# The third layer's causal attention, with queries and keys rotated in transposed form

### What does this kernel compute?

```python
def _L2_attn_ref(x, Wq, Wk, Wv, Wo):
    ...
    def _apply_rope(x, cos, sin):
        x1 = x[..., 0::2]
        x2 = x[..., 1::2]
        rx1 = x1 * cos - x2 * sin
        rx2 = x1 * sin + x2 * cos
        return jnp.stack([rx1, rx2], axis=-1).reshape(x.shape)
    ...
    q = split_heads(x @ Wq)
    k = split_heads(x @ Wk)
    v = split_heads(x @ Wv)
    q = _apply_rope(q, cos, sin)
    k = _apply_rope(k, cos, sin)
    scale = 1.0 / np.sqrt(HD)
    scores = jnp.einsum('bhqd,bhkd->bhqk', q, k) * scale
    causal = jnp.triu(jnp.ones((s, s), dtype=bool), k=1)
    scores = jnp.where(causal[None, None], NEG_INF, scores)
    attn = jax.nn.softmax(scores, axis=-1)
    ctx = jnp.einsum('bhqk,bhkd->bhqd', attn, v)
    ctx = ctx.transpose(0, 2, 1, 3)
    ...
    return ctx @ Wo
```

### What was edited?

The layer gets a function of its own. Six things differ:

- The weights of q and k are now the stationary operand and the transposed x the moving one, so that q and k come out with the head's 128 features on the partitions and the tokens along the free axis. The 32 transposes of q and k per tile are gone. Each of the 64 matmuls is 128 columns wide, where there were 16 of 512.
- The rotation works on that layout: VectorE multiplies by the cosine out of PSUM, ScalarE copies the two halves of the partitions out of PSUM crosswise, VectorE multiplies these by the signed sine and adds. GpSimd has no part in it.
- Scores, transposed probabilities and value products are 64x64 blocks for each sequence: 32 matmuls of 64 columns for each of the three, where there were 16, 8 (transposes) and 16 of 128 columns. The transpose of the probabilities is a matmul with the identity as the moving operand. The spreading over a zeroed tile is gone; ScalarE copies the result out.
- The softmax subtracts the row's maximum on VectorE and then takes one exp and one tanh over all heads, instead of 32 small activations with a bias. VectorE also does the final division.
- The loop's turn spans more tiles at once (x is transposed one turn ahead, the norm is done one turn behind), and more turns stand outside the loop.
- v is projected in three parts placed between the other steps.

```diff
+                def project_turned(out, w, g):
+                    for h in range(HG):
+                        cols = slice((g * HG + h) * HD, (g * HG + h + 1) * HD)
+                        for c in range(DC):
+                            last = nc.tensor.matmul(out[:, h * P:(h + 1) * P], w[:, c, cols], xT[:, c, :],
+                                                    start=c == 0, stop=c == DC - 1)
+                    return last
...
+                    if has(at, 0):
+                        pe.wait_ge(q_ready, i + 1)
+                        pe.wait_ge(k_ready, i + 1)
+                        if has(at, -1):
+                            pe.wait_ge(o_ready, G * i)
+                        for h in range(H):
+                            for seq in HALVES:
+                                last = nc.tensor.matmul(area_d[seq, h * SEQ:(h + 1) * SEQ], qT[:, h, seq], kT[:, h, seq],
+                                                        start=True, stop=True)
+                        last.then_inc(s_made, 1)
+                    if has(at, 1):
+                        pe.wait_ge(xT_ready, i + 2)
...
+                        project_turned(area_a, wq, 0).then_inc(q_made, 1)
...
+                        project_turned(area_b, wq, 1).then_inc(q_made, 1)
...
+                        for g in range(G):
+                            pe.wait_ge(q_swapped, G * i + G + g + 1)
+                            project_turned(of_q_and_k[g], wk, g).then_inc(k_made, 1)
+                    if has(at, 0):
+                        pe.wait_ge(v_ready, G * i + G)
+                        pe.wait_ge(p_ready, i + 1)
+                    if has(at, 1):
...
+                        project_values(0, (0,))
+                    if has(at, 0):
+                        for h in range(H):
+                            for seq in HALVES:
+                                last = nc.tensor.matmul(area_d[seq, h * SEQ:(h + 1) * SEQ], s[seq, h, :], core.ident[seq, seq],
+                                                        start=True, stop=True)
+                        last.then_inc(pT_made, 1)
+                    if has(at, 1):
+                        project_values(0, (1,)).then_inc(v_made, 1)
+                    if has(at, 0):
+                        pe.wait_ge(pT_ready, i + 1)
+                        if has(at, 1):
+                            pe.wait_ge(k_swapped, G * i + G + 1)
+                        for g in range(G):
+                            for h in range(HG):
+                                for n, seq in enumerate(HALVES):
+                                    last = nc.tensor.matmul(of_o[g][:, n * BANK + h * SEQ:n * BANK + (h + 1) * SEQ],
+                                                            v[parity][seq, g * HG + h, :], pT[seq, g * HG + h, :],
+                                                            start=True, stop=True)
+                            last.then_inc(o_made, 1)
+                    if has(at, 1):
+                        pe.wait_ge(v_ready, G * i + G + 1)
+                        project_values(1, (0, 1)).then_inc(v_made, 1)
+                        pe.wait_ge(k_swapped, G * i + 2 * G)
+                    if has(at, 0):
...
+                        pe.wait_ge(o_ready, G * i + 1)
+                        output(0)
+                    if has(at, 2):
+                        pe.wait_ge(xc_ready, i + 3)
...
+                        last.then_inc(xT_made, 1)
+                    if has(at, 0):
+                        pe.wait_ge(o_ready, G * i + 2)
+                        output(1).then_inc(y_made, 1)
...
+                def swap(scaled, n, dst, src, swapped):
+                    act.wait_ge(scaled, n)
+                    nc.scalar.copy(flat(dst[LOWER]), src[UPPER, :])
+                    nc.scalar.copy(flat(dst[UPPER]), src[LOWER, :]).then_inc(swapped, 1)
```

More of the change, by code:

```diff
@@ L551, in latent_attention @@
+        latent_attention(core)
+    else:
+        rotary_attention(core)
 def latent_attention(core):
@@ L894, in turn, with rotary_attention, flat, group @@
                         norm.dve(core, dve, i - 1, i - 1, y)
+                turns(dve, turn)
+def rotary_attention(core):
+    nc, dram = core.nc, core.dram
+    H, HD, G, HG = 16, 128, 2, 8
+    HR = HD // 2
+    WIDE = 2 * BANK
+    SCALE = HD ** -0.5
+    LOWER, UPPER = slice(0, SEQ), slice(SEQ, P)
+    HALVES = (LOWER, UPPER)
+    with Stage(core, "l2a") as st:
+        wq, wk, wv = (st.sb(n, [P, DC, H * HD]) for n in ("wq", "wk", "wv"))
+        wo = st.sb("wo", [P, H, D])
+        cosT, sinT = st.sb("cosT", [HD, P]), st.sb("sinT", [HD, P])
+        mask, keep = st.sb("mask", [P, SEQ]), st.sb("keep", [P, SEQ])
+        xc, xT = st.sb("xc", [P, D]), st.sb("xT", [P, DC, P])
+        q_cos, q_sin, k_cos, k_sin = ([st.sb(f"{n}{g}", [HD, HG, P]) for g in range(G)] for n in ("q_cos", "q_sin", "k_cos", "k_sin"))
+        qT, kT = st.sb("qT", [HD, H, P]), st.sb("kT", [HD, H, P])
+        v = [st.sb(f"v{n}", [P, H, HD]) for n in range(2)]
+        s, e = st.sb("s", [P, H, SEQ]), st.sb("e", [P, H, SEQ])
+        top, total, inv = (st.sb(n, [P, H]) for n in ("top", "total", "inv"))
+        pT, oT = st.sb("pT", [P, H, SEQ]), st.sb("oT", [HD, H, P])
+        norm = Norm(st)
+        (wq_loaded, wk_loaded, wv_loaded, wo_loaded, tables_loaded, xc_ready, xT_made, xT_ready) = st.signals(
+            "wq_loaded wk_loaded wv_loaded wo_loaded tables_loaded xc_ready xT_made xT_ready")
+        (q_made, q_scaled, q_swapped, q_ready, k_made, k_scaled, k_swapped, k_ready, v_made, v_ready) = st.signals(
+            "q_made q_scaled q_swapped q_ready k_made k_scaled k_swapped k_ready v_made v_ready")
+        (s_made, shifted, tanh_done, p_ready, pT_made, pT_ready, o_made, o_ready, y_made) = st.signals(
+            "s_made shifted tanh_done p_ready pT_made pT_ready o_made o_ready y_made")
+        area_a, area_b = core.lower[:, :WIDE], core.lower[:, WIDE:]
+        area_c, area_d = core.upper[:, :WIDE], core.upper[:, WIDE:]
+        y, xT_psum = area_b[:, :D], area_b[:, BANK:BANK + D]
+        of_q_and_k = (area_a, area_b)
+        of_o = (area_a, area_d)
+        def flat(x):
+            return x.rearrange("p h n -> p (h n)")
+        def group(x, g):
+            return x[:, g * HG:(g + 1) * HG, :]
+        def turns(engine, turn):
+            for i in range(-2, 1):
+                turn(i, i % 2, i)
+            with engine.Fori(0, 6) as n:
+                turn(2 * n + 1, 1, None)
+                turn(2 * n + 2, 0, None)
+            for i in range(13, TILES + 1):
+                turn(i, i % 2, i)
+        def has(at, ahead):
+            return at is None or 0 <= at + ahead < TILES
+        with nc.Block() as block:
+            @block.sync
+            def _(sp):
+                sp.dma_start(wq[:], chunked(dram["L2_attn_Wq"], H * HD)).then_inc(wq_loaded, 16)
+                for dst, src in ((cosT, "l2a_cosT"), (sinT, "l2a_sinT"), (mask, "causal_add_64"), (keep, "causal_mul_64")):
+                    sp.dma_start(dst[:], dram[src]).then_inc(tables_loaded, 16)
+                sp.dma_start(wk[:], chunked(dram["L2_attn_Wk"], H * HD)).then_inc(wk_loaded, 16)
+                sp.dma_start(wv[:], chunked(dram["L2_attn_Wv"], H * HD)).then_inc(wv_loaded, 16)
+                sp.dma_start(wo[:], chunked(dram["L2_attn_Wo"], D)).then_inc(wo_loaded, 16)
+            @block.tensor
+            def _(pe):
+                def project_turned(out, w, g):
[5 more added lines that the diff above has]
+                    return last
+                def project_values(g, banks):
+                    for b in banks:
+                        at = g * WIDE + b * BANK
+                        for c in range(DC):
+                            last = nc.tensor.matmul(area_c[:, b * BANK:(b + 1) * BANK], xT[:, c, :], wv[:, c, at:at + BANK],
+                                                    start=c == 0, stop=c == DC - 1)
+                    return last
+                def output(g):
+                    for h in range(g * HG, (g + 1) * HG):
+                        last = nc.tensor.matmul(y, oT[:, h, :], wo[:, h, :], start=h == 0, stop=h == H - 1)
+                    return last
+                def turn(i, parity, at):
+                    if has(at, 0):
[10 more added lines that the diff above has]
+                        pe.wait_ge(xT_ready, i + 2)
+                        if at == -1:
+                            pe.wait_ge(wq_loaded, 16)
+                        project_turned(area_a, wq, 0).then_inc(q_made, 1)
+                        if has(at, -1):
+                            pe.wait_ge(norm.y_taken, i)
+                        project_turned(area_b, wq, 1).then_inc(q_made, 1)
+                        if at == -1:
+                            pe.wait_ge(wk_loaded, 16)
+                        for g in range(G):
[5 more added lines that the diff above has]
+                    if has(at, 1):
+                        if at == -1:
+                            pe.wait_ge(wv_loaded, 16)
```

(131 more changed lines are left out.)

314 lines of the change are left out of this document (removed).

### What did one profiled run look like?

One profiled execution on the slowest core, in us unless ns is written; L12 is line 12 of the kernel. 1 busy time (PEld: TensorE's weight loads), 2 busy tenths in 40 slices (PEclk: granted clock), 3 DMA queues, 4 the chain that ended last, 5 costly groups with the idle time before them and its releaser, 6 DMA issues. The chain is left out here.

```text
span 5654.5 us, 70471 instructions
## 1 busy us (share of the span) xinstructions
PE 4449.8 (79%) x24418; PEld 2688.4 (48%) x24418; DVE 3528.7 (62%) x6118; ACT 2133.9 (38%) x3945; POOL 846.0 (15%) x827
## 2 busy tenths in 40 slices
PE   8967644999999966454899986766588888799998
PEld 5645411566666645333555554443222222255555
DVE  6867676666666656587566664355898898722222
ACT  5645431232232322322233331122488888711110
POOL 3420000232222211000222221000000000000000
PEclk9988755999999988677899998987755555599999
DMA  1000101100000000100100000000198888700000
GB/s 54 0 21 0 27 4 38 39 0 0 0 0 0 0 28 0 32 0 0 61 0 0 0 0 17 10 8 26 22 162 158 161 159 159 153 12 11 22 22 15
DMA packets 575711, 201.26 MB, mean 36 GB/s; under 512 B 541009, under 2 KB 567377, under 8 KB 572514
## 3 DMA queue, kind: packets, MB, share of 16 engines
q1 hardware_dynamic: 575618, 200.06, 16.4%
HBM read 63.71 MB, written 2.10 MB: 12 GB/s over the span
## 5 line engine op out<-in xcount | busy, mean ns | idle before, releaser
L2692 ACT ACTIVATE l3x_e<-psum,l3x_bias,l3x_ps_now 128x512 int16<-128x512 f32 (+1 forms) x768 | 697.4, 916 | 144.7 <-DVE l3x_bias L2771 140.7
L2637 PE MATMUL psum<-l3x_kT,l3x_q_now 64*128 64x512 bf16 x1024 | 527.0, 617 | 165.7 <-ACT l3x_e L2692 142.8
L2765 DVE TENSOR_REDUCE l3x_top<-psum 128x1 f32<-128x512 f32 (+1 forms) x768 | 619.1, 862 | 27.5 <-PE psum L2637 25.7
L2965 DVE TENSOR_TENSOR l3f_h<-psum,l3f_sg 128x512 f32<-128x512 f32 x128 | 88.5, 692 | 351.4 <-PE psum L2858 351.2
L2637 PEld LDWEIGHTS psum<-l3x_kT,l3x_q_now 64*128 64x128 bf16 x1024 | 85.3, 105 | 458.3 <-ACT l3x_e L2692 413.1
L2898 ACT ACTIVATE l3f_sg<-psum 128x512 f32<-128x512 f32 x128 | 76.4, 597 | 562.0 <-PE psum L2858 562.0
L2858 PE MATMUL psum<-l3f_xT,l3f_gate_w 128*128 128x512 f32 x512 | 242.6, 596 | 3.0 <-DVE l3f_h L2965 2.3
L2858 PE MATMUL psum<-l3f_xT,l3f_up_w 128*128 128x512 f32 x512 | 240.6, 592 | 0.0
L2870 PE MATMUL psum<-l3f_down_w,l3f_h 128*128 128x256 f32 x1024 | 225.6, 379 | 0.0
L2870 PEld LDWEIGHTS psum<-l3f_down_w,l3f_h 128*128 128x128 f32 x1024 | 194.6, 190 | 38.4 <-issue 13.4
L2240 POOL TENSOR_TENSOR l1a_turning<-l1a_turning,l1a_by_sin 128x1024 f32<-128x1024 f32 x64 | 150.3, 2348 | 378.1 <-DVE l1a_by_sin L2277 378.1
(11 more groups left out here) (614 smaller groups left out, 9999.5 us busy)
## 6 DMA issues: line engine op xcount, KB each, us to landing
l3x_pT<-l3x_e SPq DMA_TRANSPOSE x256, 4.3
l3f_gate_w<-in_l3f_gate SPq DMA_DIRECT2D x8, 512.0 KB, 4.1
l3f_up_w<-in_l3f_up SPq DMA_DIRECT2D x8, 512.0 KB, 5.0
l3f_down_w<-in_l3f_down SPq DMA_DIRECT2D x8, 512.0 KB, 5.9
X<-in_x SPq DMA_DIRECT2D x1, 2048.0 KB, 8.3
l0a_wo<-in_L_attn_Wo SPq DMA_DIRECT2D x1, 2048.0 KB, 12.6
l0s_ctxT<-in_ctxT SPq DMA_DIRECT2D x1, 2048.0 KB, 10.3
l0f_w<-in_l0f_w SPq DMA_DIRECT2D x1, 2048.0 KB, 16.3
```

The source lines that it names most:

```text
L2637: last = nc.tensor.matmul(place(h, part)[:, b * BANK:(b + 1) * BANK], q_now[rows, h, :], kT[rows, h // 2, (first + b) * BANK:(first + b + ...
L2692: nc.scalar.activation(e[:, h % E_BUFS, keys(part)], place(h, part), ACT.Exp, bias=bias[:, h:h + 1], scale=ps_now[:, h:h + 1], accum_out=t ...
L2765: nc.vector.tensor_reduce(top3[:, h, g:g + 1], place(h, part), X_AXIS, ALU.max)
L2965: nc.vector.tensor_tensor(h[:, u % 2, ic, :], lower[:, n % 2 * 2 * BANK + BANK:n % 2 * 2 * BANK + 2 * BANK], sg[:, n % 2, :], ALU.mult).th ...
```

### How fast was the old version?

| what | value |
|---|---|
| median of 3 runs | 5652.55 us |
| the profiled execution, its own time | 5656.3 us |
| its span in the trace | 5654.5 us |
| TensorE busy in the span | 4449.8 us (79%) |
| VectorE / ScalarE / GpSimd busy | 3528.7 / 2133.9 / 846.0 us |
| first and last copy of the transposed x of this stage (16 of them) | start at 2698.2 and 3373.1 us |
| so one turn | 674.9 / 15 = 45.0 us |
| 3100 to 3240 us: TensorE / VectorE / ScalarE / GpSimd busy | 127.13 / 84.67 / 47.78 / 37.36 of 140 us |
| the same stretch, granted TensorE clock | 0.94 of full speed |

### Did it help?

The edit saved 2.1% of the run time.

The kernel takes 5534.81 us (median of 4 runs, 5528.96 to 5535.74) against 5653.03 us before, timed beside it: a ratio of 0.9787, 95% interval [0.9776, 0.9799], 118 us less. A second timing of the unchanged kernel gave 5530.38 us, ratio 0.9778 [0.9761, 0.9795]. The profiled execution took 5528.96 us, its span 5527.2 us.

What follows compares the result with a forecast made beforehand. TensorE was taken to bound the stage; work of -3.3 us and about 4 us of waits and clock were taken as 6 us a turn, 15 turns 90 us, 5652.5 - 90 = 5562, called 5565 us, range 5515 to 5615.

Steps and rivals of the forecast that it cites:

- TensorE bounds the stage: In the changed stage, TensorE was taken as the limit, busy in 127 of 140 us, so its time per turn counts.
- The work removed and added: TensorE's work per turn, transposes, scores, value products and projections together, was to change by -3.3 us.
- The narrow instructions, taken from other stages' rows: Per turn, 64 instructions each: scores 2.25 us, transposed probabilities 2.25, value products 3.7.
- The wait and the clock: TensorE's idle time and half clock: of 6.5 us per turn about 4 were to be won.
- gap and low clock: TensorE's 3.79 us idle ahead of the value projection and that projection's half clock, together 6.5 us per turn.
- The new wait ahead of the key projection: TensorE idle about 0.8 us before the key projection, as ScalarE swaps q only behind exp and tanh.
- The 0.7 us ahead of the value products: A new TensorE idle time of 0.7 us per turn, expected before the value products.
- The reserve of 1 us: 1 us per turn kept back from the gain for the clock falling now and then.
- The length of a turn: A turn of the stage was put at 45.0 us before and about 39 us after.
- The route to a slower kernel: Narrow instructions not overlapping, at 0.117 us each: 14 us more per turn, kernel 5770 us; slower given 0.08.
- The ends of the stage: The stage's ends, outside the 15 turns, were to change the time by about nothing.

### Why was the prediction right in its direction and too small?

**The main cause.** The kernel got 118 us faster (5653.03 to 5534.81 us), and about two thirds of that is not TensorE work that was removed but a wait of TensorE that ended, and the half clock that followed it. Of 8.51 us saved per turn, 2.66 are work, 3.78 are waits and 2.07 are the clock. Before, TensorE stood still for 3.79 us in every turn ahead of the value projection, because v went into the PSUM area that VectorE had yet to read k from, and VectorE was late, partly because one of its steps took 2.67 us beside an addition on GpSimd and not 0.69. Four kernels show the parts. The kernel before with 3.6 us of matmuls that nobody reads put into that wait took 5628.35 us (5657.16 unchanged, timed beside it), so the half clock alone was worth about 29 us. With GpSimd's addition moved away from that step it took 5608.02 us (5656.77 unchanged), so the meeting with GpSimd and the clock behind it were worth 49 us. The kernel after, with the value projection held back until the first group of k was copied out, took 5584.98 us, so v's own area is worth 50 us there; the 64x64 score blocks freed it, as they fill one area where the 128x128 scores filled two. With 32 transposes per tile put back as work it took 5582.24 us, so the transposes are worth 47 us. These overlap and are not to be summed: each takes the others as they stand in its own kernel.

**TensorE bounds the stage: right.** It was busy 490.94 of 500 us afterwards (between 2740 and 3240 us), against 452.77 before, and work added to it showed in full: 3.48 us more in each steady turn. VectorE needed 26 us of a turn (forecast 29) and ScalarE 16 (forecast 15).

**The work removed and added, forecast at -3.3 us a turn: nearly right.** Measured -2.66. The narrow instructions, taken from other stages' rows, were sized well: scores 2.02 us (forecast 2.25), probabilities 2.01 (2.25), value products 3.71 (3.7), transposes gone 3.50 (3.8). The rest is that busy times overlap by 0.1 to 0.2 us at each step, so that adding them up overstates a little, and that the value projection in three parts took 7.27 us where it took 6.94 in one.

**The wait and the clock: the step that came out too small.** The forecast put gap and low clock at 6.5 us a turn, found two new waits of 0.8 and 0.7 us, and kept 1 us back for the clock falling now and then. That leaves 4.0 us, and with 3.3 of work 7.3; but the forecast went on with 6 us a turn, so that about 1 us, some 15 us for the stage, went missing in the sum with no term for it. The measured net of waits and clock is 5.85 us:

- The new wait ahead of the key projection was found where it is and as large as it is: 0.8 us forecast, 0.83 measured from step to step (0.67 of it idle), until ScalarE has copied q out.
- The 0.7 us ahead of the value products did not come (3.71 us for products of 3.7).
- The reserve of 1 us had no row behind it. The clock never fell in a steady turn; its mean was 1.00 from 2820 to 3240 us.
- The wait for the norm ended too (0.66 us), which the forecast did not have.
- The other way: gap and clock cost 6.02 us on average (3.95 + 2.07) and not 6.5, as the forecast had read the dearer of two kinds of turn that alternate.

**The length of a turn: misread, without harm to the saving.** The forecast used 45.0 us, the mean of 15 intervals from the first copy of x to the last. The first of these is the filling turn without a back part and lasted only about 31 us. From the first scores to the last it was 691.4 / 15 = 46.1 us. The saving was added up from differences, so the length did not enter it; it made the turn afterwards come out at 39 us, with 37.56 measured.

**The route to a slower kernel, narrow instructions that cost the full 0.117 us each: not taken.** Scores and transposed probabilities cost 2.02 / 64 = 0.032 us an instruction. The value products cost 3.71 / 64 = 0.058 us: half of an instruction of 128 columns (3.57 / 32 = 0.112 us), which is what half the columns cost without any overlap. So even where nothing overlaps, the narrow instruction does not cost the full price.

**The ends of the stage, forecast at nothing: right.** 2.8 us won up to the first scores, 3.7 lost after the last. There TensorE stands still for 13.6 and 1.1 us behind the last tile's softmax over all heads (9.9 and 3.1 us before), and what follows runs slower than before: 5.48 us for the value products (4.80) and 8.75 for the output projection (7.07).

### What carries over to other kernels?

A wait of an engine near its bound has two prices: the idle time, and what the clock takes from the work behind it. Before a layout is rewritten for less work, look at what ends that wait; here moving one addition on GpSimd out of the way of VectorE would have brought about 40% of the gain. And a smaller intermediate result can be worth more than its own columns when it frees a PSUM area: here the area was worth 50 us, and the narrower scores by themselves 1.62 us in each of 15 turns, 24 us.

Take the length of a turn from one steady turn, from a step's start to the same step's start, not from a first and a last copy.

### What was not expected of the hardware?

**Behind the longest waits the clock always fell, behind somewhat shorter ones only sometimes.** In the kernel before, waits of 3.79 us (3.71 in the last turn) were followed by some half clock (1.2 GHz instead of 2.4) in all 15 turns that have one, alternating between a value projection of 8.6 and of 9.7 us. In the kernel after with v held back, waits of 2.52 us were followed by it in 6 of 14 turns, and one of 2.93 us was too. Waits of 1.69 us, or two of 1.60 and 1.75 us in one turn, in variants of the kernel before, were followed by it in none. These kernels differ in more than the length of the wait, so this is an observation and not a threshold. Filling the 3.79 us with matmuls down to 0.36 ended it as well, although the work behind stood where it had stood. The Trainium skill, page "TensorE: Matmul & The Clock Gate", section "What's actually happening", has the clock set from how busy the engine has lately been, on a count that runs free of the kernel. That a wait of the same 2.52 us is followed by half clock in some turns and not in others agrees with it.

**Narrow matmuls that alternate between column halves cost less than their columns; those that alternate between row halves alone do not.** Two matmuls in turn differ in the column half for the scores (128\*64) and in both halves for the probabilities (64\*64); each of their 64 instructions costs 0.032 us. The value products (64\*128) differ in the row half alone and cost 0.058, no less than their 64 columns. The Trainium skill, page "TensorE: Matmul & The Clock Gate", section "Part 3: Packing small matmuls — row/col tiling", has small matmuls in distinct row groups run concurrently. For these value products, float32, with 64 columns moving and 128 columns of weights loaded for each, the trace does not show that. Why was not tested; the weight loads are a candidate (3.65 us for 64, beside 3.79 for the products):

```profile
2975.08 3.65 PEld L688 LDWEIGHTS psum<-l2a_pT,l2a_v 64*128 64x128 f32 x64 [0.76 <-ACT l2a_pT L732]
2975.09 3.79 PE L688 MATMUL psum<-l2a_pT,l2a_v 64*128 64x64 f32 x64
```

The fence is the timeline of the kernel after, weight loads first, then the products.

**A short step with one input is held up by GpSimd too.** In the kernel before with GpSimd's addition moved, the step that adds 1 to the exponentials took 0.42 us by itself and 1.50 us beside the addition for k, in this timeline:

```profile
3007.14 2.36 POOL L440 TENSOR_TENSOR l2a_k<-l2a_k,l2a_k_by_sin 128x1024 f32<-128x1024 f32 x1
...
3008.28 1.50 DVE L502 TENSOR_SCALAR l2a_e<-l2a_e 128x512 f32<-128x512 f32 x1
...
3012.91 0.20 DVE L512 RECIPROCAL l2a_inv<-l2a_total 128x8 f32<-128x8 f32 x1
3013.19 1.04 POOL L444 TENSOR_TENSOR l2a_s<-l2a_s,l2a_inv 128x512 f32<-128x512 f32 x1 [3.70 <-DVE l2a_inv L512]
...
3014.29 0.66 PE L355 MATMUL psum<-ident,l2a_s 128*128 128x128 f32 x4 [0.57 <-POOL l2a_s L444]
```

The last row is TensorE, and it shows the price. GpSimd's next division waits for the end of this chain of VectorE steps, and TensorE waits 0.57 us for that division. Without the 1.08 us of delay this wait would not be there; that is an estimate from the rows, and no run tests it.
